# Turning block 1 behind the first two items of an expert stage, and making the second part of the item tables there

**Profile.** The page is one execution under the profiler, slowest core; times in us unless marked ns, Lnnn a source line. Parts: engine busy times, 40 slices in busy tenths (PEclk is TensorE's granted clock), DMA queues, the critical chain, the costliest instruction groups (busy, mean ns, idle before and its releaser), DMA issues.

```text
span 393.4 us, 9838 instructions
## 1 busy us (share of the span) xinstructions
PE 350.3 (89%) x2847; PEld 334.5 (85%) x2847; DVE 280.0 (71%) x1243; ACT 260.6 (66%) x685; POOL 199.8 (51%) x345
## 2 busy tenths in 40 slices
PE   6999999999999254799999999999999999999950
PEld 4898888888888243699999999999999999999940
DVE  2688888888889999455546777667776777777760
ACT  3677888888788322377777777777777777766610
POOL 4023322322322513777753666766666766555681
PEclk9999999999999855599999999999999999999985
DMA  7812222312300100222210111111111111100110
GB/s 224 223 43 80 75 67 60 98 55 71 96 31 28 60 28 8 59 57 58 58 52 17 37 36 45 38 35 36 40 36 37 35 42 35 35 22 23 35 34 13
DMA packets 25890, 21.27 MB, mean 54 GB/s; under 512 B 2920, under 2 KB 23792, under 8 KB 25840
## 3 DMA queue, kind: packets, MB, share of 16 engines
q1 hardware_dynamic: 21744, 12.00, 10.4%
q0 software_dynamic: 4096, 8.66, 7.5%
HBM read 12.00 MB, written 8.65 MB: 52 GB/s over the span
## 4 chain that ended last, share of the span: by engine, by line
PE 69%; DVE 15%; ACT 6%; POOL 3%; issue 3%; DMA 2%; DVEq 0%; SPq 0%; POOLq 0%
PE bank L770 34%; PE bank L779 16%; PE bank L670 5%; PE bank L691 4%; ACT prob L550 3%; DVE hid L833 3%; PE bank L662 3%; PE bank L656 2%; DVE nmax L819 2%; PE bank L680 2%; PE bank L763 2%; DVE stats L842 2%; POOL out_dram L496 2%; DMA rows_all<-rows,token 1%; DVE best L860 1%
## 5 line engine op out<-in xcount | busy, mean ns | idle before, releaser
L770 PE MATMUL bank<-xT_all,w_now 128*128 x1240 | 166.0, 278 | 1.0 <-ACT xT_all L606 0.8
L770 PEld LDWEIGHTS bank<-xT_all,w_now 128*128 128x128 f32 x1240 | 153.0, 194 | 1.5 <-issue 1.5
L616 ACT ACTIVATE w_now<-w 128x512 f32 x155 | 96.4, 624 | 20.5 <-DVE act_tab L1126 13.5
L611 ACT ACTIVATE act<-bank 128x256 f32<-128x256 f32 x155 | 59.4, 383 | 57.6 <-PE bank L770 56.5
L1146 DVE TENSOR_TENSOR gated<-act,bank 128x256 f32<-128x256 f32 x155 | 64.5, 416 | 43.0 <-ACT act L611 41.2
L779 PE MATMUL bank<-w2s,gated 128*128 x620 | 94.5, 275 | 0.1
L779 PEld LDWEIGHTS bank<-w2s,gated 128*128 128x128 f32 x620 | 81.5, 192 | 0.3 <-issue 0.3
L476 POOL DMA_INDIRECT rows_all<-rows,token x64 | 62.1, 971 | 30.4 <-issue 15.0
L1154 DVE SCALAR_TENSOR_TENSOR rows_all<-bank,rows_all 128x128 f32 x155 | 53.6, 346 | 27.3 <-issue 26.2
L496 POOL DMA_INDIRECT out_dram<-rows_all,token x64 | 63.9, 999 | 17.3 <-issue 11.3
L670 PE MATMUL bank<-xT,y 128*128 128x256 f32 x128 | 36.2, 407 | 4.5 <-ACT y L538 4.5
(11 more groups left out here) (143 smaller groups left out, 460.9 us busy)
## 6 DMA issues: line engine op xcount, KB each, us to landing
xin<-in_L_attn_x_dram SPq DMA_DIRECT2D x32, 128.0 KB, 2.2
rows<-rows_all SPq DMA_DIRECT2D x15, 272.0 KB, 2.7
w<-in_L_ffn_w_dram SPq DMA_DIRECT2D x2, 1024.0 KB, 7.7
w2s<-in_L_ffn_w_dram SPq DMA_DIRECT2D x2, 512.0 KB, 7.5
rows_all<-rows,token POOLq DMA_INDIRECT x64, 2.5
out_dram<-rows_all,token POOLq DMA_INDIRECT x64
rows<-rows_all SPq DMA_DIRECT2D x2, 136.0 KB, 1.9
w_in<-in_L_attn_W_qkv_dram SPq DMA_DIRECT2D x1, 192.0 KB
```

Source lines behind the costliest of these rows:

```text
L611: act.activation(act1[:, item % 2], h_ps[item % 2][:, 0:HC * P], ACT.Silu).then_inc(act_ready, 1)
L616: act.activation(w_now[:, item % 4], w13_flat[:, bass.ds(expert, WE)], ACT.Copy).then_inc(w_placed, 1)
L770: ins = pe.matmul(h_ps[item % 2][:, c * P:(c + 1) * P], w_now[:, item % 4, c * P:(c + 1) * P], xT_flat[:, bass.ds(column, P)], start=True, ...
```

**Starting point.**

| | before |
|---|---|
| median time | 395.28 us (395.02 to 395.4) |
| profiled execution's own time | 395.52 us |
| its span | 393.4 us |
| TensorE busy | 350.3 us (89%) |
| VectorE / ScalarE / GpSimd busy | 280.0 / 260.6 / 199.8 us |
| TensorE busy, 200 to 360 us | 20.00 us of each 20 us |
| idle time of TensorE's `up` that a wait ended, from 165 us on | 0.2 us in all (for `gated`) |
| GpSimd idle before `var` in 339 to 370 us | 1.3 to 2.0 us each time |
| silu / copy of an item's weights on ScalarE, mean | 383 / 624 ns |

**Task.**

```python
qkv = einsum('bnd,ed->bne', x, W_qkv); q, k, v = ...
x = layernorm(x + softmax(q * scale @ k.T) @ v)
scores = softmax(x @ gate_w.T); top_scores, sel = top_k(scores, 2)
# per token and chosen expert e, weighted by its score and summed:
y = (silu(x @ w1[e]) * (x @ w3[e])) @ w2[e]
x = layernorm(x + y)
```

**Change tried.** TensorE turns block 1 behind `up` of item 1, and the small matmul for the second part of the tables goes right ahead of it. At `m == 1` it turns blocks 2 and 3; from `m == 2` on the order is the former one. ScalarE copies block 1 behind items 0 and 1, and block 2 ahead of the silu of item 3. VectorE names the tokens of blocks 8 to 63 ahead of counting the second part, and writes the second part of the tables behind the multiplication of item 1.

```diff
# ScalarE
             keep_block(0)
-            keep_block(1)
             for m in range(STEPS):
                 for item in range(2 * m, min(2 * m + 2, ITEMS)):
+                    if item == 3:
+                        keep_block(2)
                     silu(item)
...
-                if m + 2 < BLOCKS:
+                if m == 0:
+                    keep_block(1)
+                elif m + 2 < BLOCKS:
                     keep_block(m + 2)
# TensorE
-            for part, (lo, hi) in enumerate(((0, FIRST_ITEMS), (FIRST_ITEMS, TABLE))):
+            def find_cells(part, lo, hi):
                 pe.wait_ge(npast_ready, part + 1)
                 pe.matmul(bank[5][0:1, lo:hi], ones[0:BLOCKS, 0:1], npast[:, lo:hi], start=True, stop=True)\
                     .then_inc(cells_ready, 1)
+            find_cells(0, 0, FIRST_ITEMS)
...
             turn_block(0)
-            turn_block(1)
...
                         up(item, value[at + 1])
-                    if k == 0 and m + 2 < BLOCKS:
+                    if m == 0 and k == 1:
+                        find_cells(1, FIRST_ITEMS, TABLE)
+                        turn_block(1)
+                    if m == 1:
+                        turn_block(2 + k)
+                    if m >= 2 and k == 0 and m + 2 < BLOCKS:
                         turn_block(m + 2)
# VectorE
             list_items(0, 0, FIRST_ITEMS)
+            name_tokens(1, FIRST_BLOCKS, BLOCKS)
             count_past(FIRST_ITEMS, TABLE)
-            name_tokens(1, FIRST_BLOCKS, BLOCKS)
-            list_items(1, FIRST_ITEMS, TABLE)
...
                 if 2 * m + 1 < ITEMS:
                     multiply(2 * m + 1)
+                if m == 0:
+                    list_items(1, FIRST_ITEMS, TABLE)
```

**After the run.** The kernel now needs 0.51% less time.

| | before | after |
|---|---|---|
| median time | 395.28 us | 393.01 us |
| lowest to highest of 5 runs | 394.35 to 396.27 | 392.81 to 394.42 |
| ratio, 95% interval | | 0.9949 (0.9924 to 0.9974) |
| profiled execution's own time / span | 395.52 / 393.4 us | 394.42 / 392.3 us |

The account below looks back on a forecast made before the run. The expert stage was taken as bound by TensorE: item 0 starts 3.2 us earlier, of which about 1.75 us survives half-clock items and the wait for block 1. Forecast 393.7 us, range 393.0 to 395.3.

Parts of the forecast that it names:

- The direction and the mechanism: Whole kernel: faster by over 0.2% (0.73), because item 0 no longer waits for block 1 and most late steps follow.
- Two terms of the part in between: Items 0 to 2: half-clock items and ScalarE's hand-over put item 2 at 163.6 us; clock rises 4.5 us after dense work begins.
- The main cause: Start of the expert stage: item 0 starts at about 157.9 us instead of 161.17, 3.2 us earlier.
- How much of the start was kept: Items 0 to 2: item 2 starts at about 163.6 us, ends at 164.5 or 164.6 instead of 166.35; saves about 1.75 us.
- When the clock rises: TensorE, early expert stage: full clock some 4.5 us after dense work begins, as before, so item 2 takes 0.89 us.
- The strongest way to the other side: TensorE behind item 1: new 1.2 us gap keeps half clock until about 168 us, gain eaten, 395.9 us; no separate chance given.
- VectorE's 1.5 us for the second tables: VectorE ahead of item 2's silu: second tables and token names cost 1.5 us while it would wait anyway.
- The gain reaches the end whole: Expert stage from 165 us on: TensorE waits for almost nothing, so the start's gain reaches the end nearly whole.

**Why the prediction was right, and where its sizes were off.**

The prediction was 393.7 us with a range of 393.0 to 395.3; 393.01 us was measured. It lies inside by 0.01 us, far less than the runs scatter, so the range's edge was met by luck. The direction and the mechanism held: the start gained what was forecast, part of it was lost behind item 1, and the rest reached the end. Two terms of the part in between were mis-sized.

**The main cause.** Before the change item 0 waited for two things that it does not need: the gather of blocks 1 and 2, which came last, and, hidden behind it, the small matmul that finishes the second part of the item tables. Without them it starts 17.7 to 17.8 us after a mark between the stages (ScalarE's table load) instead of 21.0: 3.2 to 3.3 us earlier, as predicted (3.2). Of this, 2.5 us reach the end in the trace of a run at 392.65 us, and the medians differ by 2.3 to 2.6 us. It is not luck of the clock: with extra matmuls that raised the clock before or just after item 0's start in both kernels, the changed one was still 2.2 us shorter in its median span, and while nine of the changed kernel's eleven runs took 393.40 us or less, none of 64 runs of the kernel before took less than 394.15.

**The two halves.** With only the table work moved, the start stayed at 21.1 us behind the gather, and the kernel took 395.5 us against 395.1 before: VectorE's writing of the tables held up a multiplication and with it TensorE's item 4 by 0.3 us. With only the turn moved, the start was 2.3 us earlier, held back by the second small matmul, but the kernel took 395.6 us, because its clock rose late. With two idle matmuls added behind the turn of block 1 the clock rose earlier, and the same half took 393.8 us, 1.5 us less than the kernel before beside it. So the turn carries most of the gain, as far as the clock lets it; moving the tables as well brings item 0 forward by another 1.0 us and the time to 393.0 us.

**How much of the start was kept: mis-sized.** The prediction set the two first items at 2.07 us each at the half clock, then 1.6 us until ScalarE had copied block 1, 1.2 us of them idle for TensorE, so that item 2 would start about 23.5 us after the mark, and forecast a gain of 1.75 us. In the trace of a run at 392.65 us item 2 started 22.5 us after the mark: the two items took 3.56 us together, not 4.14, and item 2 followed 1.2 us behind them, 0.8 us of it idle. The gain at item 20 and at the end was 2.5 us. Even wholly at the half clock two items in a row took 3.79 us, so the 2.07 us of a single one hold something that the next item overlaps. On ScalarE, too, each step began before the one ahead of it had ended: the weight copy 0.28 us after the start of a silu of 0.38 us.

**When the clock rises: taken as one number, and it has several.** The prediction carried over 4.5 us (4.6 by the rows) between dense work and the clock's rise from the trace before. In the changed kernel it was 3.2 us in one traced run and 9.1 us in another. Nine of its eleven runs took 392.65 to 393.40 us at a mean clock of 0.950 to 0.952, two took 394.42 and 394.79 us at 0.942 and 0.943. The kernel before varies too, but less: of 27 runs, ten at a clock of 0.948 to 0.949 had a median of 394.8 us, the others, at 0.941 to 0.945, of 395.4. The Trainium skill ("TensorE: Matmul & The Clock Gate", section "Part 1: The HAM clock gate") states that the gate's watch over TensorE runs freely and is not started by the kernel, and that the moment of the rise therefore varies by 0.5 us to either side in its example of matmuls back to back. That the moment varies from run to run, these traces agree; 3.2 and 9.1 us lie much further apart than that, and here the measurement decides.

**The strongest way to the other side: real, and too weak here to turn the result.** The prediction feared that the new gap behind item 1, in which TensorE waits for ScalarE, would keep the clock at half until about 168 us, for 395.9 us in all. That does happen. With only the turn moved, ten of eleven runs had a late rise, and the 2.3 us of earlier start brought nothing: TensorE idled 1.0 us ahead of item 2 and the clock rose 8.9 us after item 0. Two idle matmuls in that gap, which moved no start, brought the rise to 5.1 us after item 0 and the median from 395.63 to 393.78 us. So there filling the gap is shown to bring the clock back. In the full change the late rise came in two of eleven runs and gave 394.4 to 394.8 us, not 395.9. With the gap filled wholly by two idle matmuls it came in none of six, with one in five of twelve; in the three traced early runs of these kernels the clock rose 3.1 to 3.5 us after item 0, before the gap. Which runs of the changed kernel are late is thus not settled; that the gap alone decides it was not shown.

**VectorE's 1.5 us for the second tables: hidden, but with little to spare.** Writing them behind the multiplication of item 1 took 1.8 us in the trace of the run at 392.65 us (1.9 in the late trace) and ended there 0.2 us before the silu of item 2 did. TensorE waits for nothing that they hold up; its one wait there is for ScalarE's copy of block 1 (0.6 us in the late trace, 0.8 us in the early one). With only the table work moved, where item 2 followed item 1 without that gap, the same writing cost 0.3 us.

**The gain reaches the end whole: right.** From the silu of item 20 to the last output's issue it is 193.26 to 193.29 us in the traces of the kernel before and of both traced runs of the changed one. What the start of this stage, bound by TensorE, had gained by item 20 was kept to the end.

**What to carry to other kernels.**

List everything that the first piece of a stage waits for, and ask for each whether that piece reads it. Where two such waits end close together, taking away only the later one uncovers the other: here the start then moved by 2.3 us instead of 3.3. Work moved out of the start lands somewhere: look at what its engine does there, as the tables cost 0.3 us once nothing hid them. When dense TensorE work starts earlier but is then broken by a short idle time, look at the granted clock behind the break in several runs before judging the change; with only the turn moved, the clock hid a gain of 1.5 us, and two cheap matmuls in the break brought it out. In the full change the same two matmuls gave 0.1 us, within the scatter.

**What was not expected of the hardware.**

Idle time of 1.0 us in a stretch of dense matmuls went with the clock at 0.50 for about 3.8 us longer (rise 8.9 us instead of 5.1 us after item 0). The work of the sort, small matmuls that kept TensorE 0.34 to 0.50 us busy in every 0.5 us for ten microseconds, never raised it: there TensorE was busy by the profile and stayed at the half clock.

Nor is idle time the only thing that goes with a late rise. With extra matmuls of the identity between those of the sort, TensorE was busy for 0.50 us of every 0.5 us from 147.0 us on in the kernel before, and the clock was still 0.50 at 157.0 us; in the changed kernel, with the same work and no idle time either, it rose at about 156.0 us.

In the changed kernel GpSimd's issue of the gather for block 2 took 2.08 us, where the mean of all gathers is 0.98; it overlaps VectorE's count for the second tables. From the timeline of the changed kernel:

```profile
155.51 1.30 DVE L1128 TENSOR_TENSOR past<-cells,item_f 64x1120 f32<-64x1120 f32 x1
155.55 2.08 POOL L476 DMA_INDIRECT rows_all<-rows,token  x1 [0.30 <-issue]
```

The Trainium skill ("SBUF — State Buffer", section "SBUF: two separate sides") states that VectorE and GpSimd share a pair of ports under an exclusive lock, and that a VectorE operation with two inputs in SBUF takes part in it against a GpSimd operation that reads SBUF. The count reads two such tensors, and the issue that overlaps it is 1.1 us longer, so the trace agrees as far as it goes. In the kernel before, the count overlaps the issue for block 1 instead, and there that one took 1.74 us and the one for block 2 took 0.94. No run moved the count alone, so the cause stays argued. Here the longer issue cost nothing, since block 1 was needed only at about 161 us.
